# Decay differences of a state-space layer: from six-row TensorE products to rows broadcast by DMA and ScalarE's bias

## The edit

The decay logarithms are stored once as f32 and read back for every tile as two rows spread over all 128 partitions, into the buffer of x, which is loaded again at the end. A transposed copy gives them per partition too. ScalarE forms each difference with its bias, eight operations of 128 columns per group, straight into PSUM; for the third group GpSimd first makes the bias, and there is one exponential of eight parts in place of one wide one. TensorE's `falls` is gone. VectorE's third tap stands ahead of head 1's weighing, `silu_x` and `silu_bc` behind the first output sum and third weighing. Some ScalarE operations are reordered.

```diff
             def rows(k, tile):
-                for f in range(2):
-                    src = d["scr"][:, 2 * tile:2 * tile + 2, half(f)]
...
+                sp.dma_start(rowB[:, 2 * k:2 * k + 2], decay[2 * tile:2 * tile + 2].unsqueeze(0).to_broadcast([P, 2, TOK]))\
+                    .then_inc(s[f"rows{k}"], 16)
...
-                    if not (final and i >= TPG - 2):
-                        sp.wait_ge(s["L_ps"], 3 * t + 3)
+                    sp.wait_ge(s["exps"], 3 * t + 3)
+                    if t + 2 < NT:
                         rows(k, t + 2)
+                    elif not k:
+                        sp.dma_start(x[:, 0:2], d["x"][:, 0:2]).then_inc(s["rows0"], 16)
...
+            def from_end(t, k):
+                po.wait_ge(s[f"rows{k}"], 16 * (t // 2) + 16)
+                end = rowB[:, 2 * k:2 * k + 2].rearrange("p h (b t) -> p b t h", t=SEQ)[:, :, CH - 1]
+                nc.gpsimd.tensor_tensor(fromend[:, k], end, aT[:, 0::2, 2 * t:2 * t + 2], ALU.subtract).then_inc(s["fromend"], 1)
...
-            def falls(t, k, hh):
-
-                pe.wait_ge(s["used"], 3 * t + hh + 1)
-                for j in range(4):
-                    for f in range(2):
...
-                        last = mm(PS[:, LB + f, col(j)], rowL[R, of:of + CH], rowR[R, to:to + CH], start=True, stop=True)
-                last.then_inc(s["L_ps"], 1)
...
+            pe.wait_ge(s["logs"], 1)
             pe.wait_ge(s["dt_sb"], 2)
+            for u in range(NU):
+                last = nc.tensor.transpose(PS[:, YB + u // 4, col(u % 4)], logs[:, col(u)], identF)
+            last.then_inc(s["dt_T"], 1)
...
-            def fall_of(t, hh):
-                ac.wait_ge(s["L_ps"], 3 * t + hh + 1)
+            def fall_of(t, k, hh):
+                if hh == 0:
+                    ac.wait_ge(s[f"rows{k}"], 16 * (t // 2) + 16)
+                ac.wait_ge(s["used"], 3 * t + hh + 1)
                 L = pair_of(LB)
-                act(L, L, ACT.Relu, scale=-1.0).then_inc(s["fall"], 1)
+                for u in range(NU):
+                    last = act(PS[:, LB + u // 4, col(u % 4)], rowB[:, 2 * k + hh, col(u)], ACT.Relu, scale=-1.0,
+                               bias=aT[:, u, 2 * t + hh:2 * t + hh + 1])
+                last.then_inc(s["fall"], 1)
                 ac.wait_ge(s["fall"], 2 * t + hh + 1)
                 act(L, L, ACT.Exp, scale=-1.0).then_inc(s["exps"], 1)
...
+            def exp_of(t, k):
+                ac.wait_ge(s["fromend"], t + 1)
+                ac.wait_ge(s["used"], 3 * t + 3)
+                for b in range(NB):
+                    for hh in range(2):
+                        last = act(PS[:, LB + b // 2, col(2 * hh + b % 2)], rowB[:, 2 * k + hh, col(2 * b + 1)], ACT.Exp,
+                                   bias=fromend[:, k, b, hh:hh + 1])
+                last.then_inc(s["exps"], 1)
...
                     if n is not None:
                         if t:
                             ac.wait_ge(s["zd"], t)
                         th_g(n, 1 - k)
+                    exp_of(t, k)
+                    if n is not None:
                         ac.wait_ge(s["xs"], t + 1)
                         th_x(n, 1 - k)
-                    exp_of(t)
...
-            link(ts(parts[:, 0], cum, less, None, ALU.mult))
...
+            ts(logs, cum, less, None, ALU.mult).then_inc(s["logs"], 1)
...
                         tap(xs[:, 1 - k], XB, prm[:, n], 2, None, order)
+                        tap(xs[:, 1 - k], XB, prm[:, n], 3, s["conv_x"], order)
                     weigh(t, 1)
                     if n is not None:
-                        tap(xs[:, 1 - k], XB, prm[:, n], 3, s["conv_x"], order)
                         gate(n, 1 - k)
+                    outs = not (first and i < 2)
+                    if outs:
+                        out_sum(2 * k, XB, 2 * t - 3)
+                    weigh(t, 2)
+                    if n is not None:
                         silu_x(n, 1 - k)
-                    weigh(t, 2)
                     if side in (0, 1):
                         silu_bc(g + 1, side)
-                    if not (first and i < 2):
-                        out_sum(2 * k, XB, 2 * t - 3)
+                    if outs:
                         out_sum(2 * k + 1, GB, 2 * t - 2)
```

More of the change, by code:

```diff
@@ L124, in bass_layers @@
         dtT = r(NU, H0)
-        rowR = r(2 * HALF, dt=BF16)
-        rowL = r(3 * HALF, dt=BF16)
+        aT = r(NU, H0)
+        fromend = r(2, NB, 2)
         sd = r(TOK)
@@ L142, in bass_layers @@
         dtv, dte, dtu, dtm, dtl, cum = (r2(TOK) for _ in range(6))
-        parts = r2(3, TOK, dt=BF16)
-        fell = r2(HALF)
-        parts2 = r2(3, HALF, dt=BF16)
+        logs = r2(TOK)
+        rowB = x
         xn0 = arena[:, early:early + KD * TOK].rearrange("p (k t) -> p k t", k=KD)
@@ L237, in bass_layers @@
             "cst_in x_in0 x_in1 first_in prm_in x1 ln_h ln_l w_in whi wlo wo_in wohi wolo zhi zlo x2 x3 x4 x4p ln_mean ln_m ln_mw ln_rc ln_rw ln_xc ln_sq ln_var ln_sd ln_xn link "
-            "dt_ps dt_v dt_set dt_abs dt_e dt_u dt_ln dt_A dt_dt dt_T dt_parts scr rows0 rows1 rowset "
-            "bc_ps x_ps g_ps T_ps L_ps Y_ps G_ps o_ps c_x c_bc th_x th_bc th_g fall exps "
+            "dt_ps dt_v dt_set dt_abs dt_e dt_u dt_ln dt_A dt_dt dt_T logs scr rows0 rows1 sq_set "
+            "bc_ps x_ps g_ps T_ps fromend Y_ps G_ps o_ps c_x c_bc th_x th_bc th_g fall exps "
             "sqd ssz ssq conv_x conv_bc xs bcs sgd xdt used yv zd gtm oacc prm f0_ps f0_sd f0_rc rows_w ol_ps ol_x ol_m tap dt_sb "
@@ L279, in bass_layers @@
         FREED = {"act": "sqd", "dve": "used yv", "pool": "ssq zlo"}
-        scr2 = nc.dram_tensor("scr2", [3, H0, HALF], BF16).ap()
+        decay = nc.dram_tensor("decay", [H0, TOK], F32).ap()
         def both(v):
@@ L333, in rows @@
             def rows(k, tile):
-                for f in range(2):
-                    src = d["scr"][:, 2 * tile:2 * tile + 2, half(f)]
[L336 to L341, removed]
+                sp.dma_start(rowB[:, 2 * k:2 * k + 2], decay[2 * tile:2 * tile + 2].unsqueeze(0).to_broadcast([P, 2, TOK]))\
+                    .then_inc(s[f"rows{k}"], 16)
             sp.dma_start(wo_raw, d["w_o"][0]).then_inc(s["wo_in"], 16)
             w_load(1, 1)
[L345 to L348, removed]
             w_load(2, 2)
-            sp.wait_ge(s["rowset"], 2)
-            sp.wait_ge(s["scr"], 32)
+            sp.wait_ge(s["logs"], 1)
+            sp.dma_start(decay, logs).then_inc(s["scr"], 16)
+            sp.wait_ge(s["scr"], 16)
             rows(0, 0)
@@ L363, in group @@
                         wo_load(t // 2)
-                    if not (final and i >= TPG - 2):
-                        sp.wait_ge(s["L_ps"], 3 * t + 3)
+                    sp.wait_ge(s["exps"], 3 * t + 3)
+                    if t + 2 < NT:
                         rows(k, t + 2)
+                    elif not k:
+                        sp.dma_start(x[:, 0:2], d["x"][:, 0:2]).then_inc(s["rows0"], 16)
+                    else:
+                        for h in range(2):
+                            sp.dma_start(x[:, 2:4, half(h)], d["x"][:, 2:4, half(h)]).then_inc(s[f"x_in{h}"], 16)
             groups(group)
@@ L417, in _ @@
             nc.gpsimd.memset(sumsq, 0.0).then_inc(s["ssz"], 1)
-            nc.gpsimd.memset(rowR, -1.0).then_inc(s["rowset"], 1)
-            nc.gpsimd.memset(rowL, 1.0).then_inc(s["rowset"], 1)
             po.wait_ge(s["ssz"], 1)
             po.wait_ge(s["ln_var"], 2)
-            nc.gpsimd.memset(sq[:, :, :], 0.0).then_inc(s["rowset"], 1)
+            nc.gpsimd.memset(sq[:, :, :], 0.0).then_inc(s["sq_set"], 1)
             def low(order):
@@ L446, in group @@
                     t, k = TPG * g + i, i % 2
+                    from_end(t, k)
                     if not (first and i == 0):
@@ L463, in _ @@
             low(2)
+            po.wait_ge(s["dt_sb"], 3)
             groups(group)
@@ L469, in _ @@
                 h, m = divmod(n, KD)
+                if n == 0:
+                    po.wait_ge(s["rows0"], 16 * (NT // 2) + 16)
+                if m == 0:
+                    po.wait_ge(s[f"x_in{h}"], 32)
                 po.wait_ge(s["ol_m"], n + 1)
@@ L653, in group @@
                     side = i - BCAT if i >= BCAT and not final else None
-                    pe.wait_ge(s[f"rows{k}"], 96 * (PPG * g + i // 2) + 96)
-                    falls(t, k, 0)
                     if side is not None:
@@ L676, in group @@
                     turn(t, k)
-                    falls(t, k, 1)
                     if n is not None:
@@ L689, in group @@
                         wide(GB, (o + 1) % 2, 1).then_inc(s["g_ps"], 1)
-                    falls(t, k, 2)
                     if outs:
@@ L717, in _ @@
             wide(LB, 0, 0).then_inc(s["x_ps"], 1)
+            pe.wait_ge(s["logs"], 1)
             pe.wait_ge(s["dt_sb"], 2)
+            for u in range(NU):
+                last = nc.tensor.transpose(PS[:, YB + u // 4, col(u % 4)], logs[:, col(u)], identF)
```

(20 more changed lines are left out.)

## The computation

```python
dt = softplus(dt + dt_bias);  A_dt = -exp(A_log) * dt
A_cumsum = cumsum(A_dt within a chunk)
Lmat = exp(segment_sum(Ac))              # exp(a[l] - a[s]), l >= s
M = (C @ B^T) * Lmat;  Y_diag = M @ x_dt
decay_states = exp(A_cumsum[..., -1:] - A_cumsum)
# the second chunk of a sequence also gets C @ states * exp(A_cumsum)
y = (Y_diag + Y_off) + D * x
out = rmsnorm(y) * norm_w * silu(gate) @ out_proj_w.T
```

## Baseline

| what | value |
|---|---|
| median of three runs | 2279.76 us (2278.97 to 2280.09) |
| the profiled execution: time, span | 2281.04 us, 2279.3 us |
| busy, whole span: PE / DVE / ACT / POOL | 2173.1 / 1603.4 / 1169.5 / 702.2 us |
| chain that ended last: PE / DVE / ACT | 85% / 9% / 3% of the span |
| six-row decay products (L613) | 1536, first at 74.7, last at 1556.6 us |
| SyncE's reads of the decay rows | 256 of 6 KB, 128 of 3 KB |
| DMA, mean | 39 GB/s |

### One profiled run, no edit

One profiled execution on the slowest core, in us unless ns is written; L12 is line 12 of the kernel. 1 busy time (PEld: TensorE's weight loads), 2 busy tenths in 40 slices (PEclk: granted clock), 3 DMA queues, 4 the chain that ended last, 5 costly groups with the idle time before them and its releaser, 6 DMA issues.

```text
span 2279.3 us, 35377 instructions
## 1 busy us (share of the span) xinstructions
PE 2173.1 (95%) x14452; PEld 1712.7 (75%) x14452; DVE 1603.4 (70%) x1705; ACT 1169.5 (51%) x1759; POOL 702.2 (31%) x330
## 2 busy tenths in 40 slices
PE   6699999999999999999999999997799989999998
PEld 5587887888888788788888878885377757777764
DVE  7667777777777777777777777776723347777765
ACT  3454554554455545555555544553532357777761
POOL 2143333343335333343333433343334300000001
PEclk9899999999999999999999999998799999999999
DMA  2110111111111011111101101110133210000001
GB/s 95 37 57 30 40 38 31 40 39 49 30 39 48 30 39 39 34 44 40 39 30 39 48 30 39 39 30 5 37 110 93 65 30 17 23 20 20 17 2 37
DMA packets 43551, 89.37 MB, mean 39 GB/s; under 512 B 13952, under 2 KB 23040, under 8 KB 43264
## 3 DMA queue, kind: packets, MB, share of 16 engines
q1 hardware_dynamic: 43392, 87.12, 12.7%
HBM read 83.82 MB, written 3.28 MB: 38 GB/s over the span
## 4 chain that ended last, share of the span: by engine, by line
PE 85%; DVE 9%; ACT 3%; issue 2%; POOL 1%; DMA 1%; SPq 0%; ACTq 0%
PE PS L573 19%; PE PS L574 17%; PE PS L575 17%; PE PS L644 5%; PE PS L809 3%; PE PS L923 3%; PE PS L613 2%; PE PS L907 2%; PE PS L640 2%; PE PS L620 2%; PE PS L567 2%; PE PS L930 1%; PE PS L894 1%; PE PS L896 1%; PE PS L895 1%
## 5 line engine op out<-in xcount | busy, mean ns | idle before, releaser
L573 PE MATMUL PS<-xnh,wh 128*128 128x512 f32 x1272 | 510.8, 402 | 10.7 <-DVE xnl L1418 5.8
L575 PE MATMUL PS<-xnh,wl 128*128 128x512 f32 x1272 | 497.8, 391 | 0.0
L574 PE MATMUL PS<-xnl,wh 128*128 128x512 f32 x1272 | 497.5, 391 | 0.0
L1464 DVE SCALAR_TENSOR_TENSOR arena<-PS,arena 128x1020 f32<-128x1020 f32 (+2 forms) x240 | 305.0, 1271 | 45.0 <-ACT arena L1118 36.2
L433 POOL TENSOR_TENSOR arena<-arena 128x1024 f32<-128x1024 f32 x64 | 173.4, 2709 | 426.4 <-ACT arena L1097 426.4
L573 PEld LDWEIGHTS PS<-xnh,wh 128*128 128x128 f32 x1272 | 239.5, 188 | 69.3 <-issue 6.6
L575 PEld LDWEIGHTS PS<-xnh,wl 128*128 128x128 f32 x1272 | 239.6, 188 | 51.0
L574 PEld LDWEIGHTS PS<-xnl,wh 128*128 128x128 f32 x1272 | 239.8, 189 | 46.3
L428 POOL TENSOR_TENSOR wl<-arena,wh 128x1024 fp32r<-128x1024 f32 x72 | 174.8, 2427 | 256.1 <-ACT wh L1080 256.1
L1085 ACT ACTIVATE PS<-PS 128x1024 f32<-128x1024 f32 x128 | 129.1, 1009 | 234.5 <-PE PS L613 234.5
L437 POOL TENSOR_TENSOR zl<-arena,zh 128x1024 fp32r<-128x1024 f32 x63 | 150.0, 2380 | 295.8 <-ACT zh L1101 295.8
(11 more groups left out here) (231 smaller groups left out, 4192.3 us busy)
## 6 DMA issues: line engine op xcount, KB each, us to landing
arena<-in_w_xg SPq DMA_DIRECT2D x72, 512.0 KB, 3.6
arena<-in_w_o SPq DMA_DIRECT2D x32, 512.0 KB, 3.6
arena<-in_w_f SPq DMA_DIRECT2D x28, 512.0 KB, 3.7
arena<-in_w_h SPq DMA_DIRECT2D x16, 257.0 KB
arena<-scr SPq DMA_DIRECT2D x256, 6.0 KB
x<-in_x SPq DMA_DIRECT2D x2, 1024.0 KB, 6.8
arena<-scr SPq DMA_DIRECT2D x128, 3.0 KB
out<-x SPq DMA_DIRECT2D x8, 256.0 KB, 2.0
```

The costliest lines, as they stand in the source:

```text
L573: mm(PS[:, bank], ah, bh, start=(n == 0), stop=False)
L574: mm(PS[:, bank], ah, bl, start=False, stop=False)
L575: last = mm(PS[:, bank], al, bh, start=False, stop=(n == len(terms) - 1))
L1464: ins = stt(o, pair_of(bank).rearrange("p q (b t) -> p q b t", t=SEQ)[:, :, :, :SEQ - k], w[:, 3 - k:4 - k], o, ALU.mult, ALU.add)
```

## On the chip

New time over old: 0.9693, so faster.

The changed kernel takes 2209.95 us (median of 4 runs, 2208.64 to 2212.06) beside 2279.85 us of the kernel before: ratio 0.9693, 95% interval 0.968 to 0.9707. That is 69.9 us less, inside the predicted range of 2175 to 2232 us and 10 us above the predicted 2200.

What follows compares the result with a forecast made beforehand. The prediction took TensorE to bound the first layer's 64 tiles. From 2279.8 us it subtracted 83 for products and restarts, added 3 net, including some 5 for new waits, and reached 2200 us, range 2175 to 2232.

Steps and rivals of the forecast that it cites:

- three slow restarts: Product behind each six-row group takes 0.43 us against 0.23 in the stream; only the third group's restart surely goes.
- TensorE bounds the tiles: While the first layer's 64 tiles run, TensorE alone sets the pace, busy 1191.87 of 1200 us, matmul after matmul.
- ScalarE's 24 small operations and the 1 MB reads per tile lie off the path: Per tile, ScalarE gains at most 5.6 us, staying under 18 of about 22; the reads stand against 39 GB/s.
- The way to slower that the prediction named: ScalarE and VectorE hand over decay banks in series, three times a tile: 24.7 us a tile, kernel 2375; slower 0.06.
- 1.3 us a tile: TensorE's gain from dropping three six-row groups and restarts, at most 1.6 us a tile; counted as 83 over 64 tiles.
- the reordered stores keep the projections from waiting: In VectorE's stream, the reordered stores with the third tap keep TensorE's projections from waiting; no separate size given.
- took back 5 us for new waits: Allowance of some 5 us, over the kernel, for new short waits of TensorE on the decay products.
- the third tap keeps the projections from waiting: In VectorE's stream, the third tap with the reordered stores keeps TensorE's projections from waiting; no separate size given.
- Crediting the products alone: Gain counted from six-row products and restarts leaving TensorE's chain: 1.3 us a tile, 83 us over 64 tiles.
- no row of products has to be waited for any more: In each tile, waiting for rows of six-row products ends; no size given.

## Review

### Why the prediction was right, and what in it was not

The main cause of the 69.9 us: TensorE, which sets the pace, has 1.41 us less work in each plain tile (one without a change of group): three groups of six-row products and two of the three slow restarts behind them. Over the 63 intervals from the first tile to the last that makes 89 us. Some 26 us of it are lost at the seven changes of group, where TensorE now waits 2.51 us for VectorE and then works at a lower clock. The start (the first tile stands 3.0 us earlier) and the end (3.1 us less from the last tile on) add 6: 89 - 26 + 6 = 69, the difference of the two profiled spans. The 6 us are not shown to come from the change: in the changed kernel with one VectorE operation moved at the changes of group they were 1.4 and 0.0 us.

That the sum came within 10 us of the prediction is in part luck: 6 us more from the plain tiles than predicted and some 6 at the start and end stand against 21 us more of waits.

**TensorE bounds the tiles: right.** The prediction read it from a TensorE that was busy 99% of the stretch and a chain with nothing but matmuls. In the changed kernel a plain tile of 20.3 us is still a chain of matmuls alone.

**ScalarE's 24 small operations and the 1 MB reads per tile lie off the path: right, and shown for the plain tiles of this order.** The kernel before without the products, with ScalarE waiting for VectorE itself and with the third tap and B's silu moved, has neither the small operations nor the reads and took 2182.24 us; the changed kernel, with both and with B's silu moved too, took 2184.03 us. Plain tiles took 20.27 us in both. The eight operations of a group take 2.4 us where one wide one took 1.01; ScalarE's busy time grew by 269.4 us, 4.2 us a tile, where the prediction allowed 5.6 at most. It holds only while the third tap stands early: with the tap put back, the longer group delayed every second tile by 0.47 us. The way to slower that the prediction named, banks handed to and fro in series at 24.7 us a tile, did not come.

**1.3 us a tile: the mechanism was right, one term too small.** The prediction took three groups at 0.33 us and, of the three slow restarts behind them (0.43 us for a product that takes 0.23 in the stream), surely one. It held that the restart behind the transposes would stay, since transposes restart the stream too. It went: a product behind the transposes takes 0.23 us of the chain, and behind the six-row products it took 0.43. So two groups gave 0.33 + 0.20 and one, behind the output products, 0.33: 1.39 us, and 1.41 was measured, 89 us over the tiles where the prediction had 83.

**That the reordered stores keep the projections from waiting: wrong, and the largest miss.** The stores are VectorE's silu operations, which the change moved behind the first output sum. The prediction took back 5 us for new waits, on the decay products. The loss was 26 us and lay elsewhere. At a change of group VectorE makes x's silu and B's silu ahead of the second output sum, and TensorE may project C only when that sum has freed the bank. Both stood ahead of it before the change as well, where TensorE waited 0.70 us; the reorder left that as it was. Now, counted from VectorE's product behind the tile's transposes, TensorE wants the bank 1.3 us earlier and the sum comes 0.5 us later, so it waits 2.51 us; then its granted clock fell to 0.54 for 3.6 us, which cost 1.5 us more. With B's silu alone moved behind the sum the kernel took 2184.03 us, 25.9 less.

The wait needs the silu's length as well as its place. B's silu took 3.39 us in the changed kernel (2.95 in the kernel before); C's, one tile later in the same place and begun while GpSimd stood idle, took 1.22 us, and TensorE waited 0.36 us. B's began 0.78 us after a GpSimd operation on SBUF and ended 1.1 us after that one's end. The Trainium skill, "SBUF — State Buffer", section "SBUF: two separate sides", says that a VectorE operation with two inputs in SBUF and a GpSimd operation that reads SBUF share a pair of ports as an exclusive lock, and that the later one is blocked until the first is done. The trace agrees, since 2.3 us of waiting and some 1.1 us of work fit the 3.39 us.

**That the third tap keeps the projections from waiting: right, but far too small a place in the argument.** The tap is the last VectorE operation that reads the bank of the x projection, which the output product wants next. With the tap alone put back behind head 1's weighing (VectorE's multiplication of the decays with C B^T) the kernel took 2281.52 us, the time of the kernel before. In the kernel before it ended at 822.57 us and the product was issued at 822.75, with the third group's products ahead of it from 822.43; take these away, and the product wants the bank earlier than a tap behind the weighing can free it. With the tap put back TensorE waited 68.1 us for it in all.

**Crediting the products alone: wrong.** In the kernel before TensorE waits for VectorE's weighing ahead of each group and signals ScalarE behind it. The prediction said that no row of products has to be waited for any more and gave that no price. With the products left out but TensorE still passing the signal, and the tap moved up, the kernel took 2270.14 us: the third signal waited in TensorE's stream for head 1's weighing, 73.1 us in all. With that signal taken out of TensorE too, it took 2182.24 us. So the two halves need each other: the early tap pays only when nothing in TensorE's stream waits for the weighing, and TensorE can use the time it gained only when the tap is early. What removing the products gives with the kernel before's order on VectorE was not run; the nearest run, the changed kernel with the tap put back, gained nothing.

### What to carry to other kernels

When work is taken off the engine that sets the pace, look at each of its next waits and ask which operation frees that bank now and how much earlier it will be wanted; an order that just met the old pace has to move too, and here the place of one tap was worth the whole gain. An instruction in an in-order stream costs its wait as well as its time, so moving an operation to another engine and taking the handover out of the stream are two gains to be counted apart. Then look at the rare tiles, the changes of group, by themselves: the plain tiles show nothing of the 26 us lost there, and an operation that had cost a wait of 0.70 us at the old pace cost 2.51 us at the new one.

### What the runs showed of the hardware that was not expected

After a wait of 2.51 us TensorE's granted clock stood at 0.97 for the first 1.3 us of new work and then at 0.54 for 3.6 us, so the price came after the wait and was 1.5 us on top of it. A shorter wait did the same, but not each time: with the products left out and TensorE still passing the signal, TensorE waited 1.87 us at the changes of group, and at four of the seven the granted clock then stood at 0.52 for 3.4 us and the interval took 25.8 us in place of 24.2. Waits of 0.78 and 1.26 us, one in each tile by turns, as with the tap put back, left the granted clock at 1.00 from 300 to 1450 us, with products of 0.39 to 0.50 us in the tiles read.

B's silu, a VectorE operation of 1.22 us when GpSimd is idle, ended 1.1 us after the GpSimd operation beside it in each of three runs: it took 2.95 us in the kernel before, 3.39 us in the changed kernel and 2.27 us with the silu moved.

And a change of form in TensorE's stream need not cost a restart: behind the transposes a wide product took 0.23 us of the chain, behind the output products 0.43.
